# GNN edge loop on one core: one edge tile in 15 assembled from on-chip columns by ScalarE and VectorE

**Trace summary.** One profiled execution on the slowest core, in us unless ns is written; L12 is line 12 of the kernel. 1 busy time (PEld: TensorE's weight loads), 2 busy tenths in 40 slices (PEclk: granted clock), 3 DMA queues, 4 the chain that ended last, 5 costly groups with the idle time before them and its releaser, 6 DMA issues.

```text
span 12679.8 us, 138413 instructions
## 1 busy us (share of the span) xinstructions
PE 7050.6 (56%) x26735; PEld 5559.1 (44%) x26735; DVE 5478.1 (43%) x13727; ACT 1286.7 (10%) x4110; POOL 9474.2 (75%) x9984
## 2 busy tenths in 40 slices
PE   5545455454545533333333333347777777777777
PEld 4444444444444533333333333335555555555555
DVE  6555555555555333333333333343333333333332
ACT  1000000000000000000000000011111111111111
POOL 5777777777777677777777777767777777777777
PEclk5555555555555555555555555555555555555555
DMA  3333333333333333333333333333333333333333
GB/s 116 92 92 92 92 92 92 92 92 92 91 92 92 107 92 92 92 92 92 92 92 92 92 92 92 92 106 87 86 87 86 86 87 86 87 87 86 86 87 93
DMA packets 980877, 1162.54 MB, mean 92 GB/s; under 512 B 504974, under 2 KB 752752, under 8 KB 980602
## 3 DMA queue, kind: packets, MB, share of 16 engines
q0 software_dynamic: 319200, 490.93, 20.0%
q1 hardware_dynamic: 661546, 671.36, 15.8%
q10 hardware_dynamic: 112, 0.04, 0.0%
HBM read 651.86 MB, written 509.46 MB: 92 GB/s over the span
## 4 chain that ended last, share of the span: by engine, by line
POOL 43%; issue 35%; DMA 11%; DVE 10%; POOLq 1%; PE 0%; SPq 0%; DVEq 0%; ACT 0%; ACTq 0%
POOL rows_ring L441 41%; DMA rows_ring<-table,src_ring 10%; DVE state_ring L971 7%; DVE rows_ring L956 3%; POOL agg L476 2%; POOLq L263 0%; PE bank L531 0%; PE bank L506 0%; SPq L345 0%; DVEq L955 0%; DMA agg<-running,row_ring 0%; DMA fix_vals<-running,fix_row 0%; POOLq L439 0%; DMA running<-fix_vals,fix_row 0%; DVE act_t L850 0%
## 5 line engine op out<-in xcount | busy, mean ns | idle before, releaser
L441 POOL DMA_INDIRECT rows_ring<-table,src_ring x9675 | 9172.6, 948 | 3066.5 <-issue 2785.6
L586 PE MATMUL bank<-w_edge_sb,attr_ring 32*128 32x96 f32 x12900 | 3150.5, 427 | 2459.1 <-DMA attr_ring<-in_ea 2458.1
L956 DVE TENSOR_TENSOR rows_ring<-bank,rows_ring 128x480 f32<-128x480 f32 x1935 | 1272.8, 658 | 6392.4 <-DMA rows_ring<-table,src_ring 6392.4
L586 PEld LDWEIGHTS bank<-w_edge_sb,attr_ring 32*128 32x128 f32 x12900 | 2842.9, 324 | 2701.9 <-issue 2611.1
L971 DVE SCALAR_TENSOR_TENSOR state_ring<-state_ring,keep_ring,rows_ring 128x96 f32<-128x96 f32 x9675 | 3114.3, 322 | 445.3 <-DVE rows_ring L956 126.6
L604 PE MATMUL bank<-attr_ring,w_h_sb 18*96 18x512 f32 x1290 | 1297.4, 1107 | 928.8 <-DMA attr_ring<-in_ea 926.6
L594 PE MATMUL bank<-lo_hot,hi_hot 128*98 128x128 bf16 x3225 | 496.2, 318 | 2019.9 <-DVE hi_hot L950 2019.9
L617 PE MATMUL bank<-w_e_sb,hid_ring 97*128 97x96 f32 x6450 | 1579.1, 432 | 0.0
L617 PEld LDWEIGHTS bank<-w_e_sb,hid_ring 97*128 97x128 f32 x6450 | 1423.6, 328 | 178.8 <-issue 178.8
L594 PEld LDWEIGHTS bank<-lo_hot,hi_hot 128*98 128x98 bf16 x3225 | 360.1, 194 | 2175.5 <-DVE hi_hot L950 2175.5
L749 ACT ACTIVATE keep_ring<-keep_mul,far_below 128x5 f32 (+1 forms) x1290 | 385.5, 299 | 7624.8 <-DVE state_ring L971 7618.2
(11 more groups left out here) (100 smaller groups left out, 986.7 us busy)
## 6 DMA issues: line engine op xcount, KB each, us to landing
running<-state_ring SPq DMA_DIRECT2D x1935, 240.0 KB, 2.0
rows_ring<-table,src_ring POOLq DMA_INDIRECT x9675, 2.5
attr_ring<-in_ea SPq DMA_DIRECT2D x1290, 80.0 KB, 2.2
src_ring<-in_src SPq DMA_DIRECT2D x1935, 2.5 KB, 1.7
attr_ring<-in_ea SPq DMA_DIRECT2D x645, 45.0 KB
feat_dram<-feat_t SPq DMA_DIRECT2D x42, 336.0 KB, 3.4
prev_t<-feat_dram SPq DMA_DIRECT2D x42, 336.0 KB, 3.6
table<-store SPq DMA_DIRECT2D x28, 336.0 KB, 2.8
```

Source lines behind the costliest of these rows:

```text
L441: pool.indirect_dma_start(rows_ring[:, r, c, :], None, table[k][:, :], bass.IndirectOffsetOnAxis(ap=src_ring[:, r, c:c + 1], axis=0),).the ...
L586: last = nc.tensor.matmul(term[r][:, c * D:c * D + D], attr_ring[0:DE0, r, c * P:c * P + P], w[:, :], start=True, stop=True)
L956: v.tensor_tensor(flat(rows_ring[:, r]), term[r][:, 0:BD], flat(rows_ring[:, r]), join).then_inc(combined[k], 1)
```

**Starting point.**

- Time, median of 3 (lowest to highest): 12684.46 us (12681.44 to 12684.64)
- Profiled execution: its own time / its span: 12681.61 us / 12679.8 us
- GpSimd (POOL) busy: 9474.2 us, 75% of the span, 9,984 instructions
- VectorE (DVE) busy: 5478.1 us, 43%, 13,727
- TensorE (PE) matmul busy: 7050.6 us, 56%, 26,735
- ScalarE (ACT) busy: 1286.7 us, 10%, 4,110
- DMA: 1162.54 MB, 92 GB/s over the span
- Chain that ended last: GpSimd 43%, issue 35%, DMA 11%, VectorE 10%
- TensorE clock granted: 0.502 of full speed

**Reference program.**

```python
h = maximum(layernorm(x), 0)
for W in (1, 2):                                   # layers 0 and 1, 32 edge attributes
    msg = h[src] @ W_msg + edge_attr_32 @ W_edge
    agg = where(isneginf(m := segment_max(msg, dst)), 0, m)
    h = leaky_relu(agg + h @ W_root + b)
x = x + h
h = maximum(layernorm(x), 0)                       # layer 2, 17 edge attributes
w = relu(edge_attr_17 @ W1.T + b1) @ W2.T + b2
agg = segment_sum(w * h[src], dst)
return x + relu(h @ Ws.T + bs + agg @ Wn.T + bn)
```

**Modification.** Of the 15 edge tiles of a turn, the last (`r == COL_R`, `c == COL_C`) is no longer gathered by GpSimd. The node features stay transposed in SBUF (`feat_all`, 96 x 12,544, one column for each node), and the round trip through DRAM goes. SyncE loads the 128 indices of that tile onto one partition in four pieces; ScalarE and VectorE load them into registers, up to 32 at a time, and copy one 96 x 1 column for each index into `col_rows`, which has two sides. Of the 128 columns ScalarE copies 104, 96 and 80 in layers 0, 1 and 2, VectorE the other 24, 32 and 48. In layers 0 and 1 TensorE multiplies them by W_msg on top of the edge term in PSUM; in layer 2 it transposes them, and VectorE copies the result to `rows_ring`. The loops of TensorE, ScalarE and VectorE hold two turns in each loop body, so that the side is a constant. The flags and digits are read in place, at an offset from the loop's register, and ScalarE's copies of them go. TensorE's node phases are unrolled.

```diff
+MAX_REGS = 32
+ACT_COLS = [[(0, 40), (40, 72), (72, 104)], [(0, 32), (32, 64), (64, 96)], [(0, 28), (28, 56), (56, 80)]]
+DVE_COLS = [(104, 128), (96, 128), (80, 128)]
+HEAD, TAIL = 3, 2
+PAIRS = (ITERS - HEAD - TAIL) // 2
+COL_R, COL_C = RING - 1, SB - 1
+POOL_TILES = [SB - (r == COL_R) for r in range(RING)]
...
-        feat_t = sb("feat_t", [D, NRING, NB * P])
-        prev_t = sb("prev_t", [D + 2, NRING, NB * P])
+        feat_all = sb("feat_all", [D + 2, NPAD])
...
+        def copy_columns(kind, copy, side, begin, end):
+
+            for first in range(begin, end, MAX_REGS):
+                stop = min(first + MAX_REGS, end)
+                _, cols = nc.values_load_multi_w_load_instructions(
+                    idx_row[0:1, first:stop], engines=[kind], min_val=0, max_val=N - 1,
+                    skip_runtime_bounds_check_because="src holds node numbers")
+                for lane, col in zip(range(first, stop), cols):
+                    last = copy(col_rows[:, side, lane:lane + 1], feat_all[0:D, bass.ds(col, 1)])
+            return last
...
+            def load_idx(i, begin, end, loaded):
+                lanes = src[begin:end, bass.ds(i * (RING * SB) + (COL_R * SB + COL_C), 1)]
+                with nc.allow_non_contiguous_dma("one index of each lane"):
+                    sp.dma_start(idx_row[0:1, begin:end], lanes.rearrange("p o -> o p")).then_inc(loaded, 16)
...
-                            sp.wait_ge(gathered[k][r], (i + 1) * 16 * SB)
+                            sp.wait_ge(gathered[k][r], (i + 1) * 16 * POOL_TILES[r])
+                            sp.sem_inc(idx_turn, 1)
                             load_src(k, (i + 1) * RING + r, r)
+
+                            sp.wait_ge(act_copied[k], i * RING + r + 1)
+                            sp.sem_inc(idx_turn, 1)
+                            load_idx(i + 1, *ACT_COLS[k][r], act_idx_loaded[r])
+                            if r == 1:
+                                sp.wait_ge(dve_copied[k], i + 1)
+                                sp.sem_inc(idx_turn, 1)
+                                load_idx(i + 1, *DVE_COLS[k], dve_idx_loaded)
...
-                        for c in range(SB):
+                        for c in range(POOL_TILES[r]):
                             pool.indirect_dma_start(
...
+                        if r == COL_R:
+
+                            pe.wait_ge(act_copied[k], (i + 1) * RING)
+                            pe.wait_ge(dve_copied[k], i + 1)
+                            last = nc.tensor.matmul(term[r][:, COL_C * D:COL_C * D + D], col_rows[:, side, :],
+                                                    MSG_W[k][:, :], start=False, stop=True)
...
-                        source = keep_mul[:, bass.ds(b * SB, SB)]
-                        if k == 2:
-                            copy = nc.scalar.copy(keep_ring[:, r, :], source)
-                        else:
...
+                        act.wait_ge(act_idx_loaded[r], (k * ITERS + i + 1) * 16)
+                        if not early:
+
+                            act.wait_ge(term_ready[k], (i - 2) * RING + COL_R + 1)
+                        act.sem_inc(act_turn, 1)
+                        copy_columns(mybir.EngineType.Activation, nc.scalar.copy, side, *ACT_COLS[k][r]
+                                     ).then_inc(act_copied[k], 1)
...
+                        if k == 2 and r == COL_R:
+                            v.tensor_copy(rows_ring[:, r, COL_C, :], turned_ps[:, 0:D]).then_inc(cols_kept, 1)
...
+                            row = rows_ring[:, r, c, :]
+                            if k < 2 and (r, c) == (COL_R, COL_C):
+                                row = term[r][:, c * D:c * D + D]
                             v.scalar_tensor_tensor(out=state_ring[:, r, c, :], in0=before_this,
-                                                   scalar=keep_ring[:, r, c:c + 1], in1=rows_ring[:, r, c, :],
+                                                   scalar=keep[:, bass.ds(b * SB + c, 1)], in1=row,
...
+                        if r == 0:
+
+                            dve.wait_ge(dve_idx_loaded, (k * ITERS + i + 1) * 16)
...
+                            copy_columns(mybir.EngineType.DVE, v.tensor_copy, side, *DVE_COLS[k]
+                                         ).then_inc(dve_copied[k], 1)
```

More of the change, by code:

```diff
@@ L65 @@
 FAR = float(1 << 20)
-assert NT % (NB * NRING) == 0 and NITERS > 3 and ITERS > 3
+assert NT % (NB * NRING) == 0 and NITERS > 3 and ITERS == HEAD + 2 * PAIRS + TAIL and HEAD % 2 == 1
 def gnn_program(nc, x, src, dst, ea32, ea17, w1_msg, w1_root, w1_edge, w2_msg, w2_root, w2_edge,
@@ L103, in gnn_program @@
         resid = sb("resid", [P, NT * D])
-        keep_mul = sb("keep_mul", [P, T])
+        keep = sb("keep", [P, T])
         digits = sb("digits", [P, 2, T], I32)
@@ L119, in gnn_program @@
         hid_ring = sb("hid_ring", [D + 1, RING, SB * P])
+        idx_row = sb("idx_row", [1, P], I32)
+        col_rows = sb("col_rows", [D, 2, P])
         row_ring = sb("row_ring", [P, NRING, NB], I32)
@@ L212, in gnn_program @@
         scanned = [sem(f"batch_scanned_{k}") for k in LAYERS]
+        act_idx_loaded = [sem(f"scalar_indices_loaded_{r}") for r in range(RING)]
+        dve_idx_loaded = sem("vector_indices_loaded")
+        cols_kept = sem("turned_columns_kept")
+        act_turn, dve_turn, idx_turn = sem("scalar_turn"), sem("vector_turn"), sem("index_turn")
+        act_copied = [sem(f"columns_copied_by_scalar_{k}") for k in LAYERS]
+        dve_copied = [sem(f"columns_copied_by_vector_{k}") for k in LAYERS]
         state_init = [sem(f"state_init_{k}") for k in LAYERS]
@@ L243, in gnn_program @@
         root_kept = sem("root_terms_kept")
-        feat_stored = {k: [sem(f"features_stored_{k}_{q}") for q in range(NRING)] for k in (0, 1, 2)}
-        prev_loaded = {k: [sem(f"features_loaded_{k}_{q}") for q in range(NRING)] for k in (1, 2, 3)}
+        s_feat_ones = sem("feature_ones_rows_ready")
         store_ready = [sem(f"store_rows_ready_{k}") for k in PHASES]
@@ L264, in edge_loop, with sided_loop @@
                 body(i, False)
+        def sided_loop(eng, body):
+            for i in range(HEAD):
+                body(i, i % 2, i == 0, i < 2, False)
+            with eng.Fori(0, PAIRS) as j:
+                body(j * 2 + HEAD, 1, False, False, False)
+                body(j * 2 + (HEAD + 1), 0, False, False, False)
+            for i in range(ITERS - TAIL, ITERS):
+                body(i, i % 2, False, False, i == ITERS - 1)
         def node_loop(eng, body):
@@ L269, in node_loop, with skewed_steps @@
                 body(i, False)
+        def skewed_steps(iters, ring, lead, follow, start=None):
+            steps = iters * ring
+            lead(0, 0, True)
+            for b in range(steps):
+                i, r = divmod(b, ring)
+                if start:
+                    start(i, r, i == 0)
+                if b + 1 < steps:
+                    lead((b + 1) // ring, (b + 1) % ring, b + 1 < ring)
+                follow(i, r, i == 0)
         def skewed_loop(eng, iters, ring, lead, follow, ahead=1, start=None):
@@ L292, in skewed_loop, with node_tile @@
                 body(i, False, iters - i)
-        def node_batch_t(i, q):
-            return bass.ds((i * NRING + q) * (NB * P), NB * P)
+        feat_cols = feat_all[:, :].rearrange("d (p t) -> d t p", t=NT)
+        def node_tile(rows, i, q, c, n=1):
+            return feat_cols[0:rows, bass.ds((i * NRING + q) * NB + c, n), :]
+        def copy_columns(kind, copy, side, begin, end):
[7 more added lines that the diff above has]
+            return last
         def node_cols(i, q):
@@ L356, in node_phase @@
                     sp.wait_ge(s_noderow_w, 16)
[L357 to L361, removed]
                 skewed_loop(sp, NITERS, NRING, loads, stores, ahead=NRING + 1)
             def load_src(k, b, r):
-                sp.dma_start(src_ring[:, r, :], src[:, bass.ds(b * SB, SB)]).then_inc(src_loaded[k][r], 16)
+                sp.dma_start(src_ring[:, r, :], src[:, bass.ds(b * SB, SB)]).then_inc(src_loaded[r], 16)
             def load_attr(k, b, r):
@@ L378, in first_loads @@
                     if k > 0:
-                        sp.wait_ge(gathered[k - 1][r], 16 * SB * ITERS)
+                        sp.wait_ge(gathered[k - 1][r], 16 * POOL_TILES[r] * ITERS)
                     load_src(k, r, r)
                     load_attr(k, r, r)
+                if k > 0:
+                    sp.wait_ge(act_copied[k - 1], RING * ITERS)
+                    sp.wait_ge(dve_copied[k - 1], ITERS)
+                for r in range(RING):
+                    load_idx(0, *ACT_COLS[k][r], act_idx_loaded[r])
+                load_idx(0, *DVE_COLS[k], dve_idx_loaded)
             def edge_phase(k):
@@ L518, in root_batch @@
                 for c in range(NB):
-                    last = nc.tensor.matmul(tile_cols(root_ps[q], c), prev_t[0:rows, q, c * P:c * P + P],
```

(69 more changed lines are left out.)

66 lines of the change are left out of this document (32 added, 34 removed).

**Effect.** Change in run time: +1.3%.

| | before | after |
|---|---|---|
| Time, median | 12684.45 us | 12852.06 us (12850.11 to 12853.1, 4 runs) |
| Ratio, 95% interval | | 1.0133 (1.0115 to 1.015): 1.3% slower |
| Span of the profiled execution | 12679.8 us | 12850.4 us |
| Layer 0, first to last gather's start | 4,044 us, 18.8 a turn | 3,924 us, 18.2 a turn |
| Layer 1 | 4,037 us, 18.8 a turn | 3,769 us, 17.5 a turn |

The layer times are read from the timeline of GpSimd; a turn is the layer's time over 215. Layers 0 and 1 gain 120 and 268 us, layer 2 loses 543 us, the rest 16 us: +171 us, the difference of the spans.

What follows compares the result with a forecast made beforehand. The prediction took GpSimd's gathers to bound the edge phases: 12,684 - 816 us for 645 gathers + 15 us for phase starts = 11,883 us. It predicted 11,885 us, between 11,820 and 12,400, with 0.73 for faster by over 0.2%.

Steps and rivals of the forecast that it cites:

- plus 15 us: Start-up and index waits at three phase starts, added to the forecast time: some 15 us.
- The edge phases are bound by GpSimd; 645 gathers are worth 816 us: Edge phases: GpSimd's gathers with idle time take 12,239 of 12,684 us; removing 645 at 1.265 us each saves 816 us.
- VectorE's 24 columns in layer 0 have 0.28 us each: Layer 0's edge phase: VectorE has 17.7 - 10.8 = 6.9 us a turn for its 24 columns, 0.28 us each.
- the same budget: Layer 2: ScalarE's 80 columns beside 3.1 us of relu a turn have the same time per column as in layer 0.
- The two sides and indices loaded a turn ahead keep latencies off the path: Edge turns: two-sided column buffer and early index loads were to keep latencies off the path; no size given.
- What decides is ScalarE, 80 ns are left for the register work: Layer 0: ScalarE has 170 ns for each of 104 columns; the copy takes about 90, leaving 80 for unpriced register work.
- the 90 ns of the copy: ScalarE's column copy alone, estimated at about 90 ns because an instruction starts 0.09 us before its predecessor ends.
- the new unrolled code nothing net: Node phases: the lost DRAM round trip of the features and the new unrolled code together were given nothing net.
- the 17.7 us allowed: Edge phases: the predicted turn after one gather of 15 goes, down from 19.0 us, if nobody else becomes slower.
- The named way to slower: ScalarE's register loads and addresses do not hide, 0.20 us a column: about 13,150 us; chance of slower overall 0.23.
- the 445 of the forecast: Node phases: the forecast said they hold only about 445 us of the time.

**Why the prediction was wrong.**

The forecast was 11,885 us: 12,684, less 816 us for 645 gathers, plus 15 us; the kernel took 12,852. The main cause is VectorE in layer 2, a sum that the forecast did not make. There the turn took 21.3 us, where GpSimd needed 17.5 and the kernel before 18.8. VectorE's own work fills 19.0 us of it, 9.7 us of this a block of 48 column copies with their register loads; 1.5 us are a stall at the turn-around of its loop (2.95 us in every second turn in which it waits for nothing that the profile shows), and 0.8 us a wait for TensorE, which had itself waited for the copies. With layer 2 alone gathered by GpSimd again the kernel took 12,319 us. Against a kernel that copies its columns from fixed places, without register loads, and came within 3 us of the forecast (11,882 us), 806 us of the excess lie in layer 2, 152 in layer 0 and 12 in the rest.

- "The edge phases are bound by GpSimd; 645 gathers are worth 816 us": right. With the columns from fixed places all three layers ran at 17.5 us a turn and the kernel took 11,882 us, 802 us below the time before. The bound of the forecast was met; the price of getting under it was not.
- "VectorE's 24 columns in layer 0 have 0.28 us each" (0.29 by its own numbers): about 0.19 us was measured, so this held. But the same sum was left out for layer 2, where VectorE has twice the columns and "the same budget" was said of ScalarE alone. This is the step that failed. A sum of busy times would not have shown it: in the kernel before VectorE was busy for 1435.68 of 4,000 us in layer 2 (the third number with a count below), 6.7 us of a turn, and 48 columns at 0.20 us make that 16.3 us, still under 17.7. The 19.0 us hold more: the gaps between scans that wait for each other, the slower reading of the flags, and a copy of the turned rows.

```profile
8600.00:12600.00 4000.00, 3063.70 (x8982) 2019.15 (x8981) 1435.68 (x3791) 719.29 (x1900) 3017.74 (x3187) 0.50 0.34 86
```

- A column costs VectorE more than a small copy suggests: 62 ns from a fixed place, 116 ns with the register in its address, and 69 to 77 ns for the register load (1.10 us for 16, 2.47 us for 32).
- The change's other cost on VectorE was missed: reading the flag at a register's offset makes the five scans of a batch 2.17 us where they took 1.74. With the flags at fixed places the kernel took 12,556 us, 296 us less, all of the gain in layer 2; the stall at the turn-around went with it, so the gain is not the flags' alone.
- "The two sides and indices loaded a turn ahead keep latencies off the path": wrong. The copies are made in the turn that uses them. TensorE waits for them before batch 2 and cannot prepare the next turn, so VectorE's next scan and its next copies wait in turn: a ring of waits. With the flags at fixed places VectorE's own work in layer 2 was 17.3 us at most and the stall was gone, and the turn was still 19.8 us: the ring alone holds it 2.3 us over GpSimd. With the same copies made one turn ahead, and their index load moved, the kernel took 12,249 us, 603 us less: the turn fell from 21.3 to 18.5 us, of which the last 1.0 us over GpSimd is VectorE's own work. The stall and 0.5 us of VectorE's work went with the ring in that run.
- "What decides is ScalarE, 80 ns are left for the register work": the mechanism and the 90 ns of the copy were right (96 ns measured), and the register loads took 62 ns a column (2.0 us for 32). The Trainium skill, in "ScalarE: Activation LUTs", section "What ACT_TABLE_LOAD costs", gives an ACTIVATE with immediate scale and bias 186 ns and 0.83 ns an element, and about 93 ns of overlap between two in a row; the trace agrees for this copy, with 187 ns of mean duration and 96 ns from start to start.
- The forecast gave "the new unrolled code nothing net", and the loop bodies of two turns no term at all: wrong. ScalarE's 104 columns should make 16.6 us in layer 0, under the 17.7 us allowed, but the turn there took 18.2 us, and ScalarE set it. The chain that ended last in layer 0 (300 to 3,900 us) is ScalarE's from end to end, with a stall at the branch of its loop of two turns (L280) in every second turn. The chain's shares, and a piece of it at one turn-around:

```profile
by line: ACT col_rows L340 41.1%; ACTq L336 32.4%; issue 24.2%; ACTq L340 1.8%; ACTq L280 0.2%; ACTq L828 0.1%; ACTq L829 0.1%
...
2018.38 2.53 issue
2020.91 0.06 ACTq L280
```

  From 2010.11 us to the same block of copies two turns later, at 2046.70, it is 36.6 us; without the 2.53 us that is 17.0 us a turn (an estimate), under GpSimd's 17.5. Copying from fixed places takes the stall and layer 0's 152 us away, fixed flags neither. No run removed the stall alone.
- The named way to slower, a column at 0.20 us on ScalarE and 13,150 us, did not happen; the engine that made the kernel slower was the other one. Moving 16 of VectorE's columns to ScalarE in layer 2 gave 12,346 us, and there ScalarE sets the turn of 18.9 us.
- The rest of the span was 562 us before, not the 445 of the forecast, because the idle time that was counted to the gathers held some 119 us of waits at phase starts; it cancels in the sum. It grew by 16 us, as allowed.

**What to carry to other kernels.**

When work is taken off the engine that sets the pace, sum the new load of every helper in every stage, with the instruction overhead at its measured interval, and not only of the helper that gets most: the pace falls to the slowest sum. Then follow what waits for the helper's result: if an engine waits for it ahead of work that the helper's next step needs, the two add up in a ring, and making the result one turn earlier can be worth more than making it faster (603 us here against 296 us for faster scans; the stall went in both). A wait that the chain of waits names (here a load behind a queue, 2.5 us) is worth only what no parallel wait covers (25 us in all).

**What the runs showed of the hardware that was not expected.**

- Loading 32 registers from SBUF mostly took 2.0 us on ScalarE and 2.1 to 2.5 us on VectorE. A register in the operand's address costs ScalarE nothing visible (96 ns from start to start either way), VectorE 54 ns (62 to 116).
- At the turn-around of VectorE's loop in layer 2 up to 3.2 us of issue appear (2.95 us ahead of the batch at 10016.30), and at that of ScalarE's loop 2.4 to 2.8 us (medians) in each layer. The instruction queue moved 17.52 MB with these four stalls; 13.25 MB with the flags fixed, where VectorE's is gone; 8.87 MB with layer 2 gathered, where ScalarE has it in two layers only; 0.30 MB with fixed columns, where neither engine has one at every turn-around; and 0.09 MB before the change. So each loop that stalls in a layer goes with some 4.3 MB. That the stall is a reload of the loop's code is read from these bytes; no run changed the length of the code alone. VectorE's stall also goes with 32 copies in place of 48 and with the copies a turn ahead. The Trainium skill, in "Runtime: NRT & Kernel Launch", section "Instruction fetch mechanics", says that a taken branch to code that is no longer held forces a fetch before execution goes on; these rows agree with that.
- The granted TensorE clock was 0.502 of full speed (1.2 GHz) over the kernel before and 1.0 (2.4 GHz) after, in all runs of the changed kernels, while the same edge matmul took 427 ns in both, and the matmul of the hidden layer 1107 and 1108 ns. So the clock explains none of the difference in these times; why it changed was not tried.
